# Graph networks with residual norms on one core: x turned ahead of the first adjacency piece, one idle matmul, one lift weight by subtraction, a residual held back

**Profile.** The page is one execution under the profiler, slowest core; times in us unless marked ns, Lnnn a source line. Parts: engine busy times, 40 slices in busy tenths (PEclk is TensorE's granted clock), DMA queues, the critical chain, the costliest instruction groups (busy, mean ns, idle before and its releaser), DMA issues.

```text
span 713.7 us, 9963 instructions
## 1 busy us (share of the span) xinstructions
PE 703.6 (99%) x4224; PEld 533.9 (75%) x4224; DVE 305.0 (43%) x532; ACT 275.4 (39%) x453; POOL 115.9 (16%) x113
## 2 busy tenths in 40 slices
PE   7999999999999999999999999999999999999997
PEld 2468888887656888888665788888855588888886
DVE  4784214415657313232665622242275652133214
ACT  5654214414554312432545422253255452124212
POOL 0262002000346000100125400100023520010000
PEclk9999999999999999999999999999999999999999
DMA  9634000001605100000340700000043000000000
GB/s 364 221 123 159 1 1 0 1 1 28 238 16 212 69 1 1 1 1 0 118 149 16 281 1 1 0 1 1 1 138 143 3 0 1 1 1 1 1 0 31
DMA packets 10236, 41.50 MB, mean 58 GB/s; under 512 B 2256, under 2 KB 3152, under 8 KB 6096
## 3 DMA queue, kind: packets, MB, share of 16 engines
q1 hardware_dynamic: 10192, 40.87, 15.7%
HBM read 38.77 MB, written 2.10 MB: 57 GB/s over the span
## 4 chain that ended last, share of the span: by engine, by line
PE 96%; DMA 2%; DVE 1%; ACT 1%; issue 0%; SPq 0%; DVEq 0%
PE agg L1046 69%; PE agg L1005 7%; PE agg L888 4%; PE den L888 4%; PE agg L1018 4%; PE den L875 3%; PE den L862 2%; DMA raw<-adj_t 2%; PE agg L1063 1%; PE den L904 1%; DVE a_lo L652 1%; PE agg L916 1%; PE den L916 0%; ACT a_hi L468 0%; ACT node_in L582 0%
## 5 line engine op out<-in xcount | busy, mean ns | idle before, releaser
L1046 PE MATMUL agg<-a_hi,stat 128*128 128x512 f32 x1056 | 334.7, 393 | 0.0
L1046 PEld LDWEIGHTS agg<-a_hi,stat 128*128 128x128 f32 x1056 | 195.8, 188 | 47.2 <-issue 8.1
L1046 PE MATMUL agg<-a_lo,stat 128*128 128x512 f32 x560 | 219.1, 391 | 0.0
L1046 PEld LDWEIGHTS agg<-a_lo,stat 128*128 128x128 f32 x560 | 105.1, 188 | 25.0 <-issue 3.2
L503 ACT ACTIVATE work<-agg 128x512 f32<-128x512 f32 x70 | 41.8, 597 | 178.0 <-PE agg L1046 177.9
L1046 PE MATMUL agg<-a_hi,xstat 128*128 128x512 f32 x256 | 101.1, 395 | 0.0
L1046 PE MATMUL agg<-a_lo,xstat 128*128 128x512 f32 x256 | 100.5, 392 | 0.0
L652 DVE TENSOR_TENSOR a_lo<-raw,a_hi 128x2048 fp32r<-128x2048 f32 x32 | 72.9, 2288 | 26.4 <-ACT a_hi L468 26.2
L675 DVE TENSOR_TENSOR work<-den,const 128x512 f32<-128x512 f32 x32 | 22.2, 692 | 142.1 <-PE den L888 142.1
L423 POOL TENSOR_TENSOR xn<-xn,spare 128x512 f32<-128x512 f32 x16 | 36.0, 2249 | 273.9 <-DVE xstat L658 273.9
L575 ACT ACTIVATE stat<-work 128x512 fp32r<-128x512 f32 x64 | 40.5, 632 | 87.8 <-DVE work L675 87.8
(11 more groups left out here) (89 smaller groups left out, 610.1 us busy)
## 6 DMA issues: line engine op xcount, KB each, us to landing
raw<-adj_t SPq DMA_DIRECT2D x32, 1024.0 KB, 5.9
x_in<-x SPq DMA_DIRECT2D x8, 256.0 KB, 5.6
node_in<-x_feat SPq DMA_DIRECT2D x14, 128.0 KB, 6.0
out<-spare SPq DMA_DIRECT2D x7, 256.0 KB, 2.0
const<-consts SPq DMA_DIRECT2D x1, 704.0 KB, 5.9
spare<-weights SPq DMA_DIRECT2D x1, 192.0 KB, 2.7
const<-consts SPq DMA_DIRECT2D x1, 129.0 KB, 10.6
work<-weights SPq DMA_DIRECT2D x1, 128.0 KB, 3.3
```

The lines of the kernel that those rows point to most:

```text
L1046: ins = nc.tensor.matmul(agg[s][:, cols(h)], stationary[:, c, at], src[s][:, c, cols(h)], start=(c == 0 and i == 0), stop=(c == CH - 1 and ...
```

**Starting point.**

| | before |
|---|---|
| time, median of 3 | 715.49 us |
| the profiled execution's own time | 715.52 us |
| its span in the profile | 713.7 us |
| TensorE busy | 703.6 us (99%) |
| TensorE weight loads | 533.9 us (75%) |
| VectorE / ScalarE / GpSimd busy | 305.0 / 275.4 / 115.9 us |
| time TensorE waits for other engines or transfers, first 120 us | 5.5 us, all of it before 26.70 us |
| granted TensorE clock | 0.999 of full speed |

**Reference program.**

```python
# x: (8, 1024, 64), adj: (8, 1024, 1024), nodemask: (8, 1024)
L0(x):  m = adj @ x;  tanh(concat([x, m]) @ W1 + b1) @ W2 + b2
L1(x):  adj @ (x @ weight) + bias
L2(x):  h = x @ W_embed;  3 times: h = relu(adj @ (h @ Wl[i] + bl[i]));  (h @ W_proj + b_proj) * mask
L3(x):  h = x;            3 times: h = relu(adj @ (h @ Wi + bi));        (h @ Wout + bout) * mask
x = layernorm(x + L0(x)); x = layernorm(x + L1(x)); x = layernorm(x + L2(x)); x = layernorm(x + L3(x))
```

**Modification.**

- The identity is loaded right behind x and before the first adjacency piece; `turn_x` runs before all of the first aggregate instead of between its halves, and ScalarE copies the turned x before it rounds the first piece.
- One idle matmul (a product of zeros at the start) instead of two, and it writes to another bank.
- The lift weight of L3's first layer was a matmul of a centred transposed matrix with the identity; it is now a subtraction on VectorE of two matrices that the host lays out (the weight and its last row repeated). The load of the stage weights grows by 64 columns for it. The lift bias is applied to each weight in an instruction of its own.
- GpSimd adds the bias to the second slot's residual only when the first slot's norm has been scaled (`ln_scaled`).
- The second slot's second dense product of the very first stage is put in front of aggregate step 10 instead of 12 (`FIRST_DENSE_AT`).

```diff
-EMBED, DEC0 = 0, D
-ENC0, IDENTITY = 2 * D, 2 * D + P
-N_STAGE = IDENTITY + P
+EMBED, ENC0 = 0, D
+DEC0, DEC0_LAST = D + P, D + 2 * P
+N_STAGE = DEC0_LAST + P
+IDENTITY = N_STAGE + N_LIFT
...
+FIRST_DENSE_AT = (5, 10)
...
             load_x(0, 0)
-            load_raw(0, 0, range(0, 2))
             sp.dma_start(eye, weights[:, IDENTITY:IDENTITY + P]).then_inc(eye_loaded, 16)
-            load_raw(0, 0, range(2, SLOTS))
+            load_raw(0, 0)
...
-            sp.dma_start(lift_bias, weights[:, N_STAGE:]).then_inc(w_loaded, 16)
+            sp.dma_start(lift_bias, weights[:, N_STAGE:IDENTITY]).then_inc(w_loaded, 16)
...
             root(0, 0, 0)
+            pool.wait_ge(ln_scaled[0], n_node(0, 1, 0))
             residual0(1, 0)
...
-            split_adj(0, 0, None, range(0, 2))
             act.wait_ge(x_turned, 2)
             for h in range(2):
                 nc.scalar.activation(node_in[h][rows(1 - h), :], den[1][rows(1 - h), 0:HALF], ACT.Copy).then_inc(x_copied, 1)
-            split_adj(0, 0, None, range(2, SLOTS))
+            split_adj(0, 0, None)
             take_messages(0, 0)
...
-            for i, at in enumerate((EMBED, DEC0)):
-                nc.vector.tensor_scalar(diff_w[:, i * P:(i + 1) * P].rearrange("p (r d) -> p r d", d=D),
-                                        stage_w[:, at:at + D].unsqueeze(1).to_broadcast([P, 2, D]),
-                                        stage_w[:, at + LAST:at + D], None, ALU.subtract).then_inc(w_diff, 1)
+            nc.vector.tensor_scalar(diff_w[:, 0:P].rearrange("p (r d) -> p r d", d=D),
+                                    stage_w[:, EMBED:EMBED + D].unsqueeze(1).to_broadcast([P, 2, D]),
+                                    stage_w[:, EMBED + LAST:EMBED + D], None, ALU.subtract).then_inc(w_diff, 1)
+            nc.vector.tensor_tensor(diff_w[:, P:2 * P], stage_w[:, DEC0:DEC0 + P], stage_w[:, DEC0_LAST:DEC0_LAST + P],
+                                    ALU.subtract).then_inc(w_diff, 1)
 
             def take_lift_weights():
 
+                at_last = const[:, BCOL["last"]:BCOL["last"] + 1]
+                dve.wait_ge(w_diff, 2)
+                nc.vector.scalar_tensor_tensor(out=diff_w[:, P:2 * P], in0=lift_bias[:, P:2 * P], scalar=at_last,
+                                               in1=diff_w[:, P:2 * P], op0=ALU.mult, op1=ALU.add).then_inc(w_lifted, 1)
                 dve.wait_ge(w_product, 1)
-                nc.vector.scalar_tensor_tensor(out=diff_w[:], in0=lift_bias,
-                                               scalar=const[:, BCOL["last"]:BCOL["last"] + 1], in1=den[1][:, HALF:HALF + N_LIFT],
-                                               op0=ALU.mult, op1=ALU.add).then_inc(w_lifted, 1)
-                dve.wait_ge(w_lifted, 1)
+                nc.vector.scalar_tensor_tensor(out=diff_w[:, 0:P], in0=lift_bias[:, 0:P], scalar=at_last,
+                                               in1=den[1][:, HALF:HALF + P], op0=ALU.mult, op1=ALU.add).then_inc(w_lifted, 1)
+                dve.wait_ge(w_lifted, 2)
...
-                pe.wait_ge(w_diff, 2)
-                nc.tensor.matmul(den[1][:, HALF:HALF + P], diff_w[:, 0:P], stage_w[:, ENC0:ENC0 + P], start=True, stop=True)
-                nc.tensor.matmul(den[1][:, HALF + P:HALF + 2 * P], diff_w[:, P:2 * P], stage_w[:, IDENTITY:IDENTITY + P],
+                pe.wait_ge(w_diff, 1)
+                nc.tensor.matmul(den[1][:, HALF:HALF + P], diff_w[:, 0:P], stage_w[:, ENC0:ENC0 + P],
                                  start=True, stop=True).then_inc(w_product, 1)
...
-                first, second = DENSE_AT[k0, s0]
+                first, second = FIRST_DENSE_AT if (k0, s0) == (0, 1) and begins(u0) else DENSE_AT[k0, s0]
...
             pe.wait_ge(idle_set, 1)
-            for _ in range(2):
-                nc.tensor.matmul(den[1][:, 0:HALF], spare[:, 0:2, :], spare[:], start=True, stop=True)
-            aggregate(0, 0, 0, 0, 8)
+            nc.tensor.matmul(den[0][:, 0:HALF], spare[:, 0:2, :], spare[:], start=True, stop=True)
             turn_x()
-            aggregate(0, 0, 0, 8, None)
+            aggregate(0, 0, 0, 0, None)
...
-    embed, dec0 = a["L2_gnn_W_embed"].T, a["L3_gnn_W0"].T
+    dec0 = twice(a["L3_gnn_W0"])
+    dec0_last = np.tile(a["L3_gnn_W0"][LAST], (P, 1))
```

More of the change, by code:

```diff
@@ L1144 @@
     }
-    embed, dec0 = a["L2_gnn_W_embed"].T, a["L3_gnn_W0"].T
+    dec0 = twice(a["L3_gnn_W0"])
+    dec0_last = np.tile(a["L3_gnn_W0"][LAST], (P, 1))
     lift_bias = np.tile(np.concatenate([a["L2_gnn_bl"][0], a["L3_gnn_b0"]]), (P, 1))
-    weights = np.concatenate([embed, dec0, a["L2_gnn_Wl"][0], np.eye(P, dtype=np.float32), lift_bias],
+    weights = np.concatenate([a["L2_gnn_W_embed"].T, a["L2_gnn_Wl"][0], dec0, dec0_last, lift_bias, np.eye(P, dtype=np.float32)],
                              axis=1)
```

**Estimate beforehand.** TensorE never waits from 28.57 us on, a point set by the second slot's last adjacency load; reaching it 1.1 us sooner plus 0.2 us less work gives 1.3 us, so 714.2 us, range 713.3 to 715.2.

**Effect.** The kernel needs nearly the same time, 0.2% more.

The kernel after takes 716.9 us (median of 13 runs, 715.45 to 718.64), the kernel before in the same comparison 715.45 us (median of 13, 715.08 to 716.68). The ratio is 1.002, 95% interval 1.0012 to 1.0027: slower, by 0.2%. Forecast were 714.2 us and a range that ended at 715.2.

The account below looks back on a forecast made before the run.

Parts of the forecast that it names:

- The step that failed: Start of the kernel: x turned ahead of the first piece is copied before 6.1 us, high parts then back to back with landings.
- The copies' half: ScalarE at the start: the turned x is copied before 6.1 us, where the copies had run from 12.42 to 13.63.
- The full queue: Loads between 15 and 25 us: already 390 and 372 GB/s; at 415 the last landing near 25.5, 1.1 us sooner.
- the 2.1 us: First slot's last low part, which the second slot's last load waits for: done near 17.9, 2.1 us sooner.
- lift matmul: TensorE behind 28.57 us: the lift matmul taken away saves 0.22 us.
- idle matmul: TensorE at the start: the idle matmul taken away lay under the first load and saves nothing.
- held residual: Second slot's residual held back: shortens a scaling that takes 1.30 us beside it, off the path.
- the earlier dense product: Second dense layer two products earlier: moves work only; in the opposing case it waits for tanh or the lift weights.
- The way to 716.0 us: Strongest opposing case: slower first aggregates or a waiting second dense layer cost more than the load returns; slower had 0.08.

**Why the prediction was wrong.**

**The main cause.** The forecast was 714.2 us, 1.3 us less than before. The time ended 0.2% higher (716.9 us against 715.45) because the load of the identity, 64 KB in 128 rows of 512 bytes, was put between x and the first adjacency piece in SyncE's order of issue. This delayed the first 1 MB piece by 1.4 to 1.7 us, and in the first 5 us the loads moved at 154 GB/s instead of 218, so that they ran out about 1 us later. With that line of issue moved ahead in the old kernel and nothing else changed, the kernel took 718.42 us against 715.52, ratio 1.004 (1.0021 to 1.0059); with the whole change kept and only the identity's load taken away (GpSimd wrote the identity), it took 714.5 us against 715.44, ratio 0.9982 (0.9973 to 0.9991); with the load kept but issued by ScalarE 714.78 us, ratio 0.9985 (0.9976 to 0.9994).

**The step that failed: the identity's load was priced at nothing.** The prediction said that, with x turned ahead of the first piece, it is copied before 6.1 us and the high parts run back to back with the landings. It took the landings as they had been before, without a reason, though the turning needs the identity and its load went in front of them. That term measured 2.9 us in the old kernel (718.42 against 715.52) and 1.9 to 2.2 us in the new one (716.66 us with the load in front; 714.78 with it issued by ScalarE and 714.5 without it, both on another chip). The copies' half was nearly right (copied by 6.99 us). The landings moved: the first piece was there at 7.85 us in the shortest execution of the new kernel and at 7.5 us in a longer one, instead of 6.1. So the last low part was done at 19.64 us and not near 17.9, and the load that waits for it was issued at 19.70 us; before it was 20.03, forecast was about 17.9. With the load issued by ScalarE the last low part was done at 17.99 us: the estimate held as soon as the landings did.

**The full queue: only 1.1 of the 2.1 us arrive, last landing near 25.5 us.** That the queue leaves little room was right, and it holds for a delay at the head as for a gain at the tail. In the first 5 us the new kernel moved 0.77 MB instead of 1.09, and the last piece landed at 26.73 us in the execution of 715.45 us, at 27.91 in that of 717.22, where 26.65 was the old value. The size was not right. The 372 GB/s that the prediction took for room between 20 and 25 us were an average: the old kernel moved 221 GB/s from 24 to 25 us and 25 from 25 to 26, so its loads ran out near 24.5 us, and without the identity's load in front they ran out between 24.0 and 24.25, at most 0.5 us sooner. The last piece landed there at 25.96 and 26.05 us, 0.6 to 0.7 us sooner than before and not 1.1. These are single executions: with the old order of loads the same piece landed at 26.65 us in one and by 25.05 us in another, so this term is known to about 1 us only.

The tail has its own part in it. In the longer execution of the new kernel the last piece was issued 0.64 us sooner than in the old kernel, took 8.52 us instead of 6.62, and between 26 and 27 us only 8 GB/s still moved, at 5% busy. The old kernel has such a tail too (25 GB/s at 6% from 25 to 26 us, nothing from 26 us to the landing at 26.65). The Trainium skill, "DMA: Bandwidth & Descriptors", section "Why a DMA increments its semaphore by 16 and not by 1", says that a transfer is complete only when each of the engines it runs on has finished its own last part. By that rule one late engine holds the whole piece; the trickle in these rows agrees. With the identity made on the chip, though, the last piece counted as landed 1.8 us after the last bytes that the profile shows, and no run explains this. Why the tail is longer in some executions isn't settled: the sequence of the loads was the same in both executions of the new kernel.

**The small terms: lift matmul 0.22 us, idle matmul and held residual nothing.** The early load and the early turning without the rest of the change took 716.87 us, the whole change 716.66 us on the same chip. The difference of 0.2 us has the size that was forecast but lies within the scatter. The traces show the lift term more clearly: from TensorE's start on the last piece to a dense product some 14 us later (L875 before, L881 after) the kernel before took 40.64 - 26.70 = 13.94 us and the kernel after 40.52 - 26.77 = 13.75:

```profile
40.64 0.93 PE den L875 x32
```

```profile
40.52 0.93 PE den L881 x32
```

The change with the identity loaded and x turned where they were before gave 716.19 us, ratio 1.0006 (0.9992 to 1.002), which is no verdict. In seven of the eight traces the time from TensorE's start on the last piece to the end of the span is 686.7 to 687.8 us, before 687.0 us (in the eighth TensorE reached that piece without a wait). So what lies behind the first aggregates scatters by about 1 us between executions, and no row shows the earlier dense product or the lift weights bringing a wait; the one wait of TensorE behind 28.57 us is 0.5 us for ScalarE near the end of the kernel, which the prediction missed and which is the same in all of them.

**The way to 716.0 us that the prediction named: not the cause.** It named slower first aggregates and a dense product that waits. The eight instructions on the first piece took 3.64 us, hardly more than the 3.50 us of the old kernel, and the turning 1.98 us instead of 1.05, under the first load. With both idle matmuls and the early load kept, and x turned early, they took 1.94 and 1.09 us, and the kernel was no faster for it: 716.87 us, against 716.66 us for the whole change. In both TensorE then waits 0.8 us for ScalarE at the first dense product. With the identity's load out of the way, turning and first aggregates start just as early or earlier, and that kernel is faster than before. The dense product put two steps earlier did not wait.

**What the early turning is worth.** With the identity's load in front in both, turning x ahead of the first piece takes the old kernel from 718.42 us to 716.87 us, 1.55 us. With that load out of SyncE's way, the early turning and the rest of the change together bring 0.7 to 0.9 us by the medians (714.78 and 714.5 against 715.44), and 1.1 to 1.3 us by the ratios. So the gain that was forecast exists, and the price of the load in front, which wasn't in the sum, was larger.

**What to carry to other kernels.**

Where the start of a kernel is bound by a full load queue, the order of issue is part of the critical path: price a small load put ahead of a big one by its own run, not by its bytes (64 KB at 415 GB/s would be 0.16 us, an estimate from the row; here it cost 1.9 to 2.9 us). A small constant that is wanted early can be made on the chip (0.56 us of GpSimd here, from the fill's start to the end of the select) or its load issued by another engine; here both were about 2 us faster than SyncE's load in front. And compare executions before trusting one landing: that of a single 1 MB load moved by 1.6 us between executions with the same loads. When a change moves a wait forward, read again every landing that the new schedule counts on, instead of taking them over from the old trace.

**What the runs showed of the hardware.**

- The same 64 KB load cost nothing visible when ScalarE issued it at 0.73 us (438 GB/s from 3 to 4 us, first matmul on the first piece at 6.37 us), and dropped the rate to 163 to 249 GB/s in four traces when SyncE issued it between x and the first piece (first piece read from between 7.56 and 8.61 us on). Over the first 5 us these four moved 154 to 188 GB/s and the four traces without that load in front 215 to 229. The Trainium skill, "DMA: Bandwidth & Descriptors", section "Issuing engines are not separate DMA queues", says that loads from different engines run on the same 16 DMA engines and that issuing from several saves only the time of issue. That time was 0.46 us here (first piece issued at 1.18 instead of 1.64 us), and the first piece came 1.3 to 1.6 us sooner than in the two traces of the kernel after. So the measurement goes further than the rule; what within the loads makes up the rest isn't shown.
- TensorE's granted clock fell after an idle stretch. With the identity's load moved ahead in the old kernel, TensorE did nothing from 5.27 to 8.72 us, and the granted clock was 0.50 from 10 to 12 us, that is 1.2 instead of 2.4 GHz (third column from the end):

```profile
8.00:10.00 2.00, 1.28 (x4) 0.54 (x6) 0.00 (x0) 1.39 (x1) 0.00 (x0) 0.71 0.98 406
10.00:12.00 2.00, 2.00 (x6) 0.60 (x4) 1.45 (x1) 1.42 (x2) 0.00 (x0) 0.50 1.03 434
```

  But the first two pieces took TensorE 5.35 us in that trace against 5.22 us in the kernel before, whose rows of the clock read 1.00 there, and the last piece was late by no more than the first (2.34 and 2.47 us). So the low reading explains 0.13 us of the delay at most. The rows of the clock and the length of the instructions don't go together in the first 10 us: in the kernel after, with TensorE idle from 5.74 to 7.96 us, they read 1.00 and the first piece's eight instructions took 3.64 us; in the kernel with the identity made on the chip they read 1.00 too, and eight took 1.94 us. What sets the pace there isn't shown.
- Executions of one kernel differ here by more than the medians of two kernels: 715.45 to 718.64 us for the kernel after. Two executions of it that were read differ by 1.7 us in span, 1.2 us of it in the landing of a single 1 MB load.
